# MLP input rounding in the attention part, and an MLP part with stages one step apart

### Which function is being tuned?

```python
def reference(x, txt, W, b, Wq, bq, ..., Wo, bo, w_gate, w_up, w_down):
    h = tok(x, W, b)                      # 32 images, 196 patches of 3*16*16 -> 256
    h = concatenate([h, txt], axis=1)     # + 128 text rows: 324 rows x 256 for each image
    h = h + attn(layernorm(h), Wq, bq, Wk, bk, Wv, bv, Wo, bo)   # 16 heads of 16, causal
    h = h + ffn(layernorm(h), w_gate, w_up, w_down)
    return h

def fp4_quant_dequant(x):                 # blocks of 16 along the last axis
    xb = x.reshape(shape[:-1] + (shape[-1] // 16, 16))
    scale = maximum(max(abs(xb), axis=-1, keepdims=True) / 6.0, 1e-12)
    idx = searchsorted(_MID, abs(xb / scale))
    return (_GRID[idx] * sign(xb / scale) * scale).reshape(shape)   # grid 0, .5, 1, 1.5, 2, 3, 4, 6

def fp4_linear(x, w):
    return einsum('bsk,nk->bsn', fp4_quant_dequant(x), fp4_quant_dequant(w))

def ffn(x, w_gate, w_up, w_down):         # 256 -> 704 -> 256
    h = silu(fp4_linear(x, w_gate)) * fp4_linear(x, w_up)
    return fp4_linear(h, w_down)
```

### Which lines change?

Attention part: an image's `h1` rows are normalised and rounded (FP4) here, one image behind the projection, and stored to a second tensor `xq_dram`. That makes eleven steps "x2 ..." in the list: statistics, shift, block maxima, scaling and two sums on DVE; normalising and a square on ACT; root and the last product on POOL. The normalising of `xn` moves from DVE to ACT. The list has a new order, and there is one more iteration at the end. The exponent mask is replaced: `q = (sq + ADDEND) - (sq + ADDEND + y)` up to sign, with `sq` a BF16 square by ACT.

MLP part: no statistics and no rounding of the input. Four stages, XT, G, HT, DN, one step apart. A product by the scale is made once, and the split in high and low parts is made after the transpose, where before both parts were multiplied on POOL and both were transposed. Transposes are now of plain fp32 data: 2 for x and 6 for h, where there were 4 and 12 in fp32r. `gu` is one buffer where there were two.

```diff
 def pipeline(eng, n_images, body):
-    for it in range(-1, n_images + 2):
+    for it in range(-1, n_images + 3):
...
+    ("h0b",), MAX_A[0], ("x2 stats",), ("xnT", 0), ("attend", 1, 0), ("exp", 2, 0), MAX_A[1], ("xnT", 1), ("tok", 1),
+    ("exp", 2, 1), ("attend", 1, 1), ("x2 root",), MAX_A[2], ("w", 0), ("exp", 2, 2), ("x2 shift",), ("qk", 0),
+    MAX_A[3], ("exp", 2, 3), ("x2 norm",), ("attend", 1, 2), ("w", 1), ("tok", 1), MAX_A[4], ("rest", 0), ("tok", 1),
...
+    ("patches lo",), ("w", 7), ("exp", 1, 2), ("v", 2), ("xn shift",), ("neg", 1), ("neg out", 1), ("proj", 0),
+    ("xn",), ("exp", 1, 3), ("w", 8), ("proj", 1),
...
+                def x2_products():
+                    pool.wait_ge(x2_q_done, n - 2)
+                    pool.tensor_tensor(blocks(x2_out[:]), blocks(x2_q), spread(x2_scale[:], CH, NB2),
+                                       ALU.mult).then_inc(x2_out_done, 1)
...
+                    if what == "x2 stats":
+                        wait_lin_free(dve, Iteration(n - 1, other, 0, k.n_images), ("proj", 1))
+                        for c in range(NC):
+                            ins = dve.bn_stats(x2_stats[:, c, :], h1[:, c, :])
...
+                    elif what == "x2 scale":
+                        dve.wait_ge(x2n_done, done)
+                        dve.tensor_reduce(x2_amax[:], blocks(x2n[:]), AX.X, ALU.max,
+                                          apply_absolute_value=True).then_inc(x2_amax_done, 1)
...
+                        dve.tensor_tensor(blocks(x2_y), blocks(x2n[:]), spread(x2_inv[:], CH, NB2),
+                                          ALU.mult).then_inc(x2_y_done, 1)
+                    elif what == "x2 t":
+                        dve.wait_ge(x2_sq_done, done)
+                        dve.scalar_tensor_tensor(x2_t[:], x2_sq, ADDEND, x2_y, ALU.add,
+                                                 ALU.add).then_inc(x2_t_done, 1)
+                    elif what == "x2 q":
+                        dve.wait_ge(x2_t_done, done)
+                        dve.scalar_tensor_tensor(x2_q, x2_sq, ADDEND, x2_t[:], ALU.add,
+                                                 ALU.subtract).then_inc(x2_q_done, 1)
...
+                def normalise():        # of ACT; it was three tensor_scalar of DVE
+                    for c in range(NC):
+                        ins = act.activation(xn[:, c, :], h0[other][:, c, :], ACT.Identity,
+                                             bias=xshift[:, c:c + 1], scale=rstd[:, c:c + 1])
...
+        gu = ps("gu", [P, 3 * BANK])
+        turn_h = ps("turn_h", [P, 2 * BANK])
+        turn_x, down = (ps(a, [P, BANK])[:, 0:D] for a in ("turn_x", "down"))
...
+        XT, G, HT, DN = 0, 1, 2, 3
+        STEPS_B = NT + DN
...
+            for s in range(STEPS_B):    # POOL: all that it does for a tile
+                t = tile(s, G)
+                if t is not None:
+                    pool.tensor_tensor(blocks(hq[t % 2][:, 0:FF]), blocks(q[:]), spread(scale[:], P, NB_H),
+                                       ALU.mult).then_inc(hq_done, 1)
...
+            for s in range(STEPS_B):    # DVE, waits left out
+                t = tile(s, G)
+                    dve.tensor_tensor(h[:], silu[:], gu[:, FF:2 * FF], ALU.mult).then_inc(h_done, 1)
+                t = tile(s, XT)
+                    take_lo_of_negative(xqT_lo[t % 2][:], turn_x.rearrange("p (j n) -> p j n", n=P),
+                                        xqT_hi[t % 2][:]).then_inc(xT_lo_done, 1)
+                t = tile(s, G)
+                    dve.tensor_reduce(amax[:], blocks(h[:]), AX.X, ALU.max, apply_absolute_value=True)
+                    dve.tensor_scalar(long[:], amax[:], LONG / 6.0, SCALE_MIN * LONG, ALU.mult, ALU.max)
+                    dve.tensor_scalar(scale[:], amax[:], 1.0 / 6.0, SCALE_MIN, ALU.mult, ALU.max)
+                    dve.reciprocal(inv[:], long[:]).then_inc(inv_done, 1)
+                    dve.tensor_tensor(blocks(y[:]), blocks(h[:]), spread(inv[:], P, NB_H), ALU.mult)
+                t = tile(s, DN)
+                    dve.tensor_tensor(ot[t % 2][:], down, res[t % 2][:], ALU.add).then_inc(out_done, 1)
+                t = tile(s, HT)
+                    take_lo_of_negative(hqT_lo[:], turn_h[:, 0:FP].rearrange("p (i n) -> p i n", n=P), hqT_hi[:])
+                t = tile(s, G)
+                    dve.scalar_tensor_tensor(t_sum[:], sq[:], ADDEND, y[:], ALU.add, ALU.add)
+                    dve.scalar_tensor_tensor(q[:], sq[:], ADDEND, t_sum[:], ALU.add, ALU.subtract)
...
+            for s in range(STEPS_B):    # PE, in this order: G of s-1, XT of s, DN of s-3, HT of s-2
+                t = tile(s, G)
+                    pe.wait_ge(xT_lo_done, t + 1)
+                    wait(pe, h_done, t)
...
+                t = tile(s, HT)
+                    pe.wait_ge(hq_done, t + 1)
+                    wait(pe, hT_lo_done, t)
+                    for i in range(len(KH)):
+                        ins = pe.transpose(turn_h[:, i * P:(i + 1) * P], hq[t % 2][:, i * P:(i + 1) * P], ident[:])
```

More of the change, by code:

```diff
@@ L73 @@
 SCALE_MIN = 1e-12
[L75 removed]
+ADDEND = 1.375 * 2.0 ** 22
+ROOT = (5 / 32 * 2.0 ** 22) ** 0.5
+LONG = 1.0 + 2.0 ** -22
 NB_X, NB_H = D // QB, FF // QB
+FP = 6 * P
 GU_CHUNKS = [(0, 512), (512, 1024), (1024, 2 * FF)]
@@ L167, in active @@
         return k.quantises
-    if kind in ("xnT", "qk", "v", "part 1"):
+    if kind in ("root", "xn shift"):
+        return k.embeds
+    if kind == "patches lo":
+        return k.loads
+    if kind in ("xnT", "qk", "v", "part 1", "rest", "last"):
         return k.qkv
@@ L175, in active @@
         return k.projects
+    if kind.startswith("x2"):
+        return k.finishes
     return k.attends
@@ L288, in phase_a @@
         h1 = sb("h1_rows", [CH, NC, D])
+        x2_stats = sb("x2_stats", [CH, NC, 6])
+        x2_meanvar = sb("x2_meanvar", [CH, NC, 2])
+        x2_vareps, x2_rstd, x2_shift = (sb(f"x2_{a}", [CH, NC]) for a in ("vareps", "rstd", "shift"))
+        NB2 = NC * D // QB
+        x2_amax, x2_scale, x2_long, x2_inv = (sb(f"x2_{a}", [CH, NB2]) for a in ("amax", "scale", "long", "inv"))
+        x2n = sb("x2_n", [CH, NC * D])
+        x2_t = x2_out = x2n
+        x2_y = x2_q = xn[:].rearrange("p c d -> p (c d)")
+        x2_sq = att[:].rearrange("p c d -> p (c d)").bitcast(BF16)[:, 0:NC * D]
         w_in, w_y, w_m, w_out = (sb(f"w_{a}", [P, P]) for a in ("in", "y", "m", "out"))
@@ L480, in body @@
                         mask(step)
-                    elif step[0] == "qk" and step[1] % 2 == 1:
-                        rest_of(step[1] // 2)
-                    elif step[0] == "part 1":
+                    elif step[0] == "rest":
+                        rest_of(step[1])
+                    elif step[0] == "last":
                         last_part(step[1])
-                    elif step[0] == "h0":
+                    elif step[0] == "root":
                         root()
-                    elif step[0] == "patches":
+                    elif step[0] == "patches lo":
                         split_patches(n + 2, p)
[L489 to L494, removed]
+                    elif step[0] == "h0b":
+                        biased()
+                    elif step[0] == "x2 root":
+                        x2_root()
+                    elif step[0] == "x2 out":
+                        x2_products()
             pipeline(pool, NI, body)
@@ L982, in phase_b @@
[L982 to L1008, removed]
+        silu, h, y, t_sum, q = (sb(f"{a}_b", [P, FF]) for a in ("silu", "h", "y", "t", "q"))
@@ new lines, in phase_b @@
+        sq = sb("sq_b", [P, FF], BF16)
+        amax, scale, long, inv = (sb(f"{a}_b", [P, NB_H]) for a in ("amax", "scale", "long", "inv"))
+        hq = [sb(f"hq{i}", [P, FP]) for i in range(2)]
+        xqT_hi, xqT_lo = ([sb(f"xqT_{a}{i}", [P, KD, P], F32R) for i in range(2)] for a in ("hi", "lo"))
+        hqT_hi, hqT_lo = (sb(f"hqT_{a}", [P, len(KH), P], F32R) for a in ("hi", "lo"))
+        gu = ps("gu", [P, 3 * BANK])
+        turn_h = ps("turn_h", [P, 2 * BANK])
+        turn_x, down = (ps(a, [P, BANK])[:, 0:D] for a in ("turn_x", "down"))
@@ L1010, in phase_b @@
         weights_in = [sem(f"{a}_in") for a in ("gate", "up", "down")]
-        x_in = [sem(f"x_in{i}") for i in range(2)]
+        xq_in = [sem(f"xq_in{i}") for i in range(2)]
         res_in = [sem(f"res_in{i}") for i in range(2)]
         stored = [sem(f"stored{i}") for i in range(2)]
[L1014 to L1019, removed]
@@ L1057, in columns @@
-        def columns(k, lag):
-            lo = 0 if k.on(lag + BEHIND) else FF
-            hi = QW if k.on(lag) else FF
-            return (slice(lo, hi), slice(lo // QB, hi // QB)) if lo < hi else None
-        def tiles(eng, body):
-            for it in range(NT + OUT):
-                body(Step(it, it % 2, it // 2))
+        cleared, ident_made = sem("cleared"), sem("ident_made")
+        w_turned, w_hi_done, w_kept = sem("w_turned"), sem("w_hi_done"), sem("w_kept")
```

(72 more changed lines are left out.)

485 lines of the change are left out of this document (166 added, 319 removed).

### What does the profiler show before the change?

One profiled execution on the slowest core, in us unless ns is written; L12 is line 12 of the kernel. 1 busy time (PEld: TensorE's weight loads), 2 busy tenths in 40 slices (PEclk: granted clock), 3 DMA queues, 4 the chain that ended last, 5 costly groups with the idle time before them and its releaser, 6 DMA issues. The chain is left out here.

```text
span 2216.7 us, 39676 instructions
## 1 busy us (share of the span) xinstructions
PE 1947.3 (88%) x15200; PEld 1510.2 (68%) x15200; DVE 1749.4 (79%) x3071; ACT 1049.8 (47%) x2075; POOL 1212.3 (55%) x1209
## 2 busy tenths in 40 slices
PE   3899999999999999999999848888888888888888
PEld 3677777777777777777776536666666666666666
DVE  5577676767676777677766349999999999999995
ACT  1355455555545455545554324444444444444443
POOL 5345454544454454545444216666666666666664
PEclk8799999999999999999999659999999999999997
DMA  5464645556465546464635021111111111111100
GB/s 117 69 95 83 94 84 83 94 81 96 75 100 79 91 79 101 77 99 78 103 59 78 14 62 34 36 37 36 36 37 36 41 39 36 36 36 36 36 30 29
DMA packets 129906, 141.94 MB, mean 64 GB/s; under 512 B 19894, under 2 KB 124854, under 8 KB 129718
## 3 DMA queue, kind: packets, MB, share of 16 engines
q1 hardware_dynamic: 122806, 138.40, 35.8%
q10 hardware_dynamic: 6912, 1.00, 0.3%
HBM read 51.25 MB, written 23.40 MB: 34 GB/s over the span
## 5 line engine op out<-in xcount | busy, mean ns | idle before, releaser
L548 DVE TENSOR_REDUCE maxima<-maxp 108x2 f32<-108x648 f32 (+2 forms) x448 | 415.1, 927 | 279.1 <-PE maxp L818 278.7
L727 ACT ACTIVATE probs<-expp 108x648 f32<-108x648 f32 (+2 forms) x512 | 364.3, 711 | 398.0 <-PE expp L843 374.5
L467 POOL TENSOR_SCALAR_AFFINE_SELECT probs<-probs 108x216 f32<-108x216 f32 (+1 forms) x512 | 239.2, 473 | 492.4 <-ACT probs L727 489.9
L1128 POOL TENSOR_TENSOR q_b<-t_b,m_b 128x960 f32<-128x960 f32 (+2 forms) x85 | 192.3, 2263 | 271.9 <-DVE t_b L1190 271.9
L815 PE MATMUL maxp<-kst,qst 96*108 96x108 bf16 (+2 forms) x1536 | 272.6, 271 | 28.4 <-DMA kst<-parts 14.3
L843 PE MATMUL expp<-qst,kst 99*108 99x324 bf16 (+2 forms) x1536 | 241.7, 267 | 33.0 <-DMA qst<-negparts 18.5
L815 PEld LDWEIGHTS maxp<-kst,qst 96*108 96x108 bf16 x1536 | 165.7, 133 | 112.7 <-DVE maxima L548 58.4
L59 PE MATMUL gu<-wgu_hi,xqT 128*128 128x512 f32 (+1 forms) x486 | 216.0, 444 | 6.7 <-ACT xqT L1298 6.7
L864 PE MATMUL attp<-probs,vblk 108*32 108x324 f32 (+2 forms) x3072 | 221.6, 370 | 0.0
L818 PE MATMUL maxp<-mask_qk,identb 108*108 108x108 bf16 (+2 forms) x896 | 219.4, 251 | 0.0
L843 PEld LDWEIGHTS expp<-qst,kst 99*108 99x108 bf16 x1536 | 143.6, 131 | 96.4 <-DMA qst<-negparts 33.4
(11 more groups left out here) (191 smaller groups left out, 5034.5 us busy)
## 6 DMA issues: line engine op xcount, KB each, us to landing
qst<-parts SPq DMA_DIRECT2D x192, 162.0 KB, 5.4
kst<-parts SPq DMA_DIRECT2D x192, 162.0 KB, 7.5
patches<-in_xT SPq DMA_DIRECT2D x32, 588.0 KB, 4.6
h_dram<-h_rows SPq DMA_DIRECT2D x32, 324.0 KB
xt<-h_dram SPq DMA_DIRECT2D x81, 128.0 KB, 2.4
res<-h_dram SPq DMA_DIRECT2D x81, 128.0 KB, 2.1
out_rows<-ot SPq DMA_DIRECT2D x81, 128.0 KB, 2.1
h<-in_txt SPq DMA_DIRECT2D x32, 108.0 KB
```

The source lines that it names most:

```text
L467: pool.affine_select(out=at, in_=at, compare_op=ALU.is_ge, fill=0.0, base=0, pattern=[[0, nh], [1, CH]], channel_multiplier=-1).then_inc(p ...
L548: dve.tensor_reduce(rowmax[half][:, h:h + nh, c].rearrange("p (a h) -> p a h", a=2), src, AX.X, ALU.max).then_inc(maxp_free, 1)
L727: act.activation(dst, expp[0:CH, 0:banks, 0:per * w], ACT.Exp, scale=SCALE).then_inc(expp_free, 1)
```

### How long did it take before?

| what | value |
|---|---|
| time, median of three (lowest, highest) | 2210.34 us (2206.11, 2213.74) |
| the profiled execution's own time | 2218.46 us |
| its span | 2216.7 us |
| PE busy | 1947.3 us (88%) |
| DVE busy | 1749.4 us (79%) |
| ACT busy | 1049.8 us (47%) |
| POOL busy | 1212.3 us (55%) |
| granted TensorE clock, mean | 0.94 |
| last row of maxima of the attention part on DVE (line 548) | starts at 1251.85 us |
| DVE, sum of 128x960 (line 1190), mean of one | 1126 ns |
| DVE, product of 128x704 in the MLP part (line 1230), mean of one | 2417 ns |
| DVE, scaling of 128x256 (line 1227), mean of one between 1500 and 1600 us | 426 ns |
| DVE, largest of a block, 128x704 (line 1213), mean of one between 1500 and 1600 us | 877 ns |
| DVE, statistics of 128x256 (line 1169), mean of one between 1500 and 1600 us | 414 ns |
| DVE, normalising 108x256 (line 637), mean of one between 600 and 700 us | 426 ns |
| POOL, sum of 108x768 (line 493), mean of one between 600 and 700 us | 1819 ns |
| POOL, products of 128x960 (line 1149), mean of one | 1918 and 2358 ns |

### What was expected?

It took PE to bound attention and, after the change, the MLP part in place of DVE: 2210 - 175 (MLP) + 33 (attention) + 13 (last iteration), about 2080 us, range 2000 to 2150.

### What happened to the run time?

The kernel now needs 7.4% less time.

The changed kernel takes 2046.3 us (median of four runs, 2044.34 to 2050.37), the kernel before in the same comparison 2212.04 us: a ratio of 0.9257, 95% interval 0.9234 to 0.9281, or 166 us less. The net is made of two large differences of opposite sign. The last row of maxima of the attention part starts at 1402.2 us, where it was 1251.85 us: the attention part takes 150 us more. From there to the end of the span it is 640.3 us (2042.5 less 1402.2), where it was 964.9 us: the MLP part takes 325 us less. (Both halves are read from the two profiled executions, whose spans differ by 174 us. What the last iteration adds lies behind the last row of maxima and is counted with the MLP part.)

A forecast was written before the change was run, and what follows sets the result against it.

The forecast's parts named there:

- the MLP part to give 175 us: MLP part: 84 steps of 8.9 us are 750 us, with 35 us of weight preparation 785, against some 960 before.
- the attention part to take 33: Attention part: most added DVE and POOL work hides under PE; 1 us more for each image, 33 us in all.
- the last iteration 13: End of the attention part: one more iteration, which only finishes the last image, adds 13 us.
- the mechanism: MLP part: DVE, the bound, loses work and two of three long POOL operations beside it; PE then sets the pace.
- the 1 us of contention that was added: MLP tile: DVE's operations sum to about 7 us, taken as 8 with some contention left.
- PE's sum: MLP tile on PE: gate/up 3.8 us, down product 3.3 and transposes 1.6 make 8.7 us, 8.9 with waits.
- The first term: MLP tile on PE: twelve gate/up matmuls of 512 columns at 0.23 us and six of 384 make 3.8 us.
- The down product: MLP tile on PE: eighteen matmuls of the down product at 0.18 us make 3.3 us.
- The transposes: MLP tile on PE: eight fp32 transposes at an estimated 0.2 us make 1.6 us.
- What lies outside the steps: MLP part beyond its 84 steps: 35 us for preparing the weights.
- DVE frees PE's score buffers in order, so I add 1 us for each image: Attention part: DVE, about 90% busy with some 5 us more per image, delays PE by 1 us each, 33 us.
- The way to a slower kernel: DVE bounds attention, 5 us or more per image, 180 us; MLP tile 10.3 us; about 2270 us; chance of slower 0.04.

### Why was the prediction right about the sum, and wrong about both of its halves?

The forecast time of 2080 us was 34 us above the measured 2046 and inside its range of 2000 to 2150. But it expected the MLP part to give 175 us, the attention part to take 33, and the last iteration 13. Measured were 150 us more up to the last row of maxima, and 325 us less behind it, where the last iteration lies too (10 us by the run without the added work). Like for like these are errors of 163 us (162 less forecast, 325 measured) and 117 us (33 more forecast, 150 measured), and they nearly cancelled. So the agreement of the sum is no support for the steps.

**The main cause of the measured outcome** is that in the MLP part DVE is no longer held up beside POOL's long operations, and PE has less to do for each tile. With POOL's two products by the scale cut to 32 of 960 columns, and nothing else changed but zeros written once, the kernel before fell from 2214.2 to 2049.5 us and its tile from 10.70 to 8.63 us. Three DVE operations that took 2.52, 1.84 and 1.01 us beside POOL take 0.89, 0.23 and 0.19 without it, 4.1 of the 4.4 us by which DVE's work for a tile fell. The other way round, two useless 704-column products on POOL put into the changed kernel brought it from 2046 to 2138 us. Each of these two is a single run, but 165 and 92 us are far above the 1% by which the runs of one kernel differ here. The remaining 1.8 us of a tile are PE's by the traces: 1.1 from the down product with its last piece padded from 64 to 128 rows, 0.5 from eight transposes in place of sixteen, and the rest from gate/up matmuls that stand together. No run tested these one by one, and 1.4 us of hold-up that was left on DVE had to go as well to let PE get there.

Against that stands the attention part's loss of 150 us, which is not the price of its new work: with all of that work left out the kernel still took 2036.5 us. With POOL's long split of the patches moved to the end of the list, and ACT's normalising of xn (the attention's input rows) moved ahead of the transfers that it issues, it took 1909.3 us, with all work done.

**MLP part: the mechanism was right, the terms of PE too large.** That DVE was the bound, that it lost time beside POOL and that PE would be the next bound all held: undisturbed, the scaling of 128x704 took 0.89 us (0.9 forecast), DVE's operations add up to 7.0 us by their means (7 forecast), and the one POOL product that is left meets three operations that it doesn't hold up (two that read PSUM and a reduction), so the 1 us of contention that was added did not come. The step that failed is PE's sum, 3.8 + 3.3 + 1.6, made 8.9 with waits. The first term was good (3.9 measured). The down product was taken at 0.18 us a matmul from the old kernel's rows; that pace held a ragged piece of 64 rows among pieces of 128, and without it the matmuls start 0.12 us apart, 2.2 us for eighteen. The transposes, put at 0.2 us each without a row behind it, take 0.7 us in all for eight. PE hardly waits, some 6 us in the whole part. 2.0 us too many in each of 84 steps are 170 us. What lies outside the steps was put too low: the part, 785 us as forecast, came out at 640, of which 84 steps of 6.87 us are 577, and the other 63 (35 forecast) prepare the weights and finish the last image.

**Attention part: the step that failed is "DVE frees PE's score buffers in order, so I add 1 us for each image".** It priced the added load (5 us of DVE for each image; 6.2 measured, 33.1 us busy with it and 26.9 without), and the load turned out to cost next to nothing: with the two placings below mended and all of the work done the image took 37.3 us, beside 36.9 before. DVE had idle time enough. The cost came from where the new list puts two old things, 4.8 us an image. A difference of 128x128 on DVE, step 7 of the weight rounding, stands right beside POOL's 2.7 us split of the patches and takes 3.08 us in place of 0.28. And xn, moved to ACT, stands behind three transfers that ACT issues in 2.28 us. PE waited 2.7 us for xn and 1.2 us for the v rows in each image, and then ran for some 4 us at 1.2 GHz. Moving POOL's split away, alone, brought the kernel from 2046 to 1970 us; moving xn ahead of the transfers, alone, to 2015; both, to 1909, with the granted clock of the part back from 0.93 to 1.00. The list was in the diff with both neighbours side by side, and the row of the 2.52 us scaling showed what such a neighbour does; the forecast used it for the MLP part and not for the new list.

**The way to a slower kernel** (DVE as the bound of the attention part, 5 us an image, and an MLP tile of 10.3 us) named a loss of the right size for the wrong reason: PE idled while DVE was at 80%, held up and not full. Its other half, the tile at 10.3 us on a chain of transpose, split, sums and product, did not come; PE waited for some 6 us there in all 81 tiles. Its time of 2270 us is also not what its parts give: 84 steps of 10.3 us and 35 us are 900, only 60 less than 960, so 2210 + 180 - 60 is about 2330 us.

**What holds DVE up.** The runs show it by operation: a shift of three numbers a row on DVE took 2.56 us beside one POOL operation and 3.60 us beside two in a row, and ended with POOL's; a step with one tensor in SBUF went from 0.19 to 0.90 us beside useless POOL products. Beside POOL too, a reduction (0.88 us) and a product with one factor in PSUM (0.88 us) kept their time. The Trainium skill, page "SBUF — State Buffer", section "SBUF: two separate sides", calls the port pair that VectorE and GpSimd share an exclusive lock, held for the whole instruction, which a VectorE operation needs if it runs in a two-port mode or has two SBUF inputs while GpSimd reads SBUF. The traces here agree with that in these numbers; which mode an operation ran in they don't show.

### What carries over to other kernels?

Read a planned order by neighbours: wherever GpSimd has an operation of microseconds, look which VectorE steps with two SBUF inputs, or small steps on one, fall beside it and what stands behind them, for here even three numbers waited to its end. Moving the small step only handed the wait to the next one (25 us gained), moving the long one freed nearly all of them (77 us). A product for a later image on an engine that also issues transfers belongs ahead of them. When two obstacles stand on one path, test them together before either is cleared: taken away alone the hold-up gave 77 us and the place of xn 31, both together 137, more than the sum.

### What did the runs show of the hardware?

- VectorE beside GpSimd: an operation of 3 numbers in each of 108 rows took 2.56 us beside one GpSimd operation of 2.77 us, and 3.60 us over the end of one and the whole of the next; alone it takes 0.18 us.
- TensorE: a matmul of 64 rows between matmuls of 128 rows has a mean of 381 ns, where those of 128 have 303 and less; a group of six that holds one takes 1.1 us, a group of six of 128 rows 0.7 us, both with the granted clock at 1.00; no run changed the rows alone. The Trainium skill, page "TensorEngine Tiling (Array Packing)", section "Key Properties", says that a change of the tiling mode drains TensorE; whether this is what is seen here was not tested.
- TensorE's clock: with PE busy for 1.35 of 4 us in front, the next 4 us were granted 0.50 (1.2 GHz), 4 more 0.65, and then 1.00. The Trainium skill, page "TensorE: Matmul & The Clock Gate", section "What's actually happening", has those two levels and lets activity release the lower one; the trace agrees.
- Plain fp32 transposes of 128x128 started 0.1 us apart (0.57 us for six), where six fp32r ones, one of them of 64 columns, took 0.44 us in the kernel with POOL's products cut. What the MLP part saves on transposes is their number.
- ScalarE: issuing one transfer holds it for 0.73 us (median of 192), so three stand 2.28 us ahead of the next operation of its list.
